# A two-layer kernel with 16 adapters on one core: sums of norms, hits, PSUM banks, masks and fetches rearranged

## The chip, the cores and the metric

The kernel runs on one core of a Trainium2 chip. The metric is the device time of one execution in microseconds (us), as the median over several runs. All arithmetic is float32, or float32 split into a rounded part and a remainder for the large products.

## The reference, cut to what matters

`x` has 64 sequences of 32 rows of 512. `codebook` has 64 values, `ids` gives each sequence one of 16 adapters.

```
delta = lora_B @ lora_A * 0.5
cb = codebook / max(|codebook|, 1e-8);  thresholds = (cb[:-1] + cb[1:]) * 0.5
norm = (w0 + delta) / exp(scale_log)            # scale per row of w0 and group of 128 columns
w = ((cb[searchsorted(thresholds, norm)] - norm) + norm) * exp(scale_log) + delta
x1 = x + x @ w.T                                # layer 0
out = x1 + x1 @ W1[ids].T                       # layer 1, one 512 x 512 matrix per sequence
```

The thresholds aren't sorted; the search is the binary one of six levels. So the kernel finds the intervals that this search can reach (up to 64 steps), keeps the 8 largest in a fast path and has a loop for more, which these inputs don't enter.

## The kernel before

Every large product is three products: rounded by rounded, remainder by rounded and rounded by remainder; "high" and "low" name the rounded part and the remainder. The identity is added into the weights, so that the residual needs no addition.

**Fetches.** From the 64 ids VectorE makes ranks, TensorE the order, and ScalarE writes `order_i` (L592). The sequences are then fetched in that order, 64 KB each, with addresses from registers, into four chunks of 16 slots (`gather`, L290). SyncE fetches chunk 0, slots 12 to 15 of chunk 1, and chunks 2 and 3 (L344 to L347); ScalarE's queue fetches slots 0 to 11 of chunk 1 between its masks.

**Weights of layer 0**, in four row blocks m of 128 outputs. TensorE makes delta as four float32 products of 64 rows each (`delta_of`, L949), each of which shows as two instructions. VectorE adds w0 and multiplies by 1/scale (`normalise`, L841, two operations) for m = 0 and 2; GpSimd does it for m = 1 and 3 (L445) from ScalarE's copy of delta, and ScalarE copies the result into PSUM (`norm_copy`, L616). Then ScalarE makes eight masks, Relu of norm minus step (`masks_of`, L546), and VectorE picks with eight `copy_predicated` (`pick`, L822) a value into q, which GpSimd has filled with a first value (`first_q`, L429). Four VectorE operations finish the block (`finish_block`, L853), ScalarE rounds it (`w0_high`, L560), VectorE makes the remainder (`w0_low`, L862). The values for the picks come from eight `hit` operations on VectorE (L781).

**Halves of x.** Chunks 0 and 2 are rounded by ScalarE (`x_high`, L556, 1 operation), chunks 1 and 3 by GpSimd, and GpSimd makes all remainders (`x_low`, L434).

**Layer 0** on TensorE is 16 groups (m, c) of 12 products of 128 x 512, in the order of `L0_ORDER` (L55). A group writes the PSUM bank of its chunk (c = 3: one bank per m) and waits until ScalarE has evicted the bank's earlier group (`x1_out`, L564). ScalarE's order is written out by hand (L628 to L700): masks, evictions, roundings, and the issue of the first w1 loads behind evictions. Its engine and each other one works strictly in its written order.

**Layer 1** is 23 tiles of 128 rows, 12 products each. VectorE splits the rows (L901), TensorE multiplies (L1027), ScalarE evicts (L588) and GpSimd stores with an indirect DMA (L492). The 16 matrices w1 stream through a ring of 8 slots; each gets the identity, a rounding on ScalarE (L582) and a remainder on VectorE (L283).

## Time and profile before

| what | us |
|---|---|
| median of 3 runs (lowest to highest) | 153.32 (152.67 to 155.25) |
| the profiled execution, own time | 154.11 |
| its span in the profile | 152.3 |
| TensorE busy | 126.9 (83%) |
| VectorE busy | 114.3 (75%) |
| ScalarE busy | 89.4 (59%) |
| GpSimd busy | 78.3 (51%) |

The span is what the trace shows, from the first instruction to the last; the profiled execution's own time is 1.8 us longer. The share of TensorE is an average over two halves, which the rows below tell apart. In rows, PE is TensorE, DVE VectorE, ACT ScalarE, POOL GpSimd and SP SyncE; a "q" behind a name is the engine's sequencer, and L981 is line 981 of the kernel. All float32 products count as `MATMUL`; those on the rounded parts take one instruction.

### The profile page before, as it was taken

Reading aid. Unit: us, or ns where it says so; the run is one execution under the profiler, and the core shown is the slowest. Engines: PE = TensorE matmul, PEld = TensorE weight load, DVE = VectorE, ACT = ScalarE, POOL = GpSimd, SP = SyncE. Lnnn points to the kernel's source line nnn. Section 1 sums busy time; section 2 is a strip of 40 time slices with the busy share of each in tenths; the row PEclk is TensorE's granted clock in tenths of the full one; section 3 lists DMA queues with packets and bytes.
Section 4 is the critical chain, followed back from the end, with each engine's and each line's share of the span. In section 5 each row is a group of like instructions: output and inputs, shape, how many; then the busy total and the mean of one; then the engine's idle time right before and its main releaser. Section 6 shows DMA issues by size and latency. Waiting matters only on the chain.

```text
span 152.3 us, 2866 instructions
## 1 busy us (share of the span) xinstructions
PE 126.9 (83%) x526; PEld 101.0 (66%) x527; DVE 114.3 (75%) x182; ACT 89.4 (59%) x146; POOL 78.3 (51%) x74
## 2 busy tenths in 40 slices
PE   0199607739990999999999998999999999999980
PEld 0199505426770777777778776887888888868850
DVE  0689989894989628396499559678989979999910
ACT  2359899909966247767366083299718268573111
POOL 7715999796999940000000026436525654867920
PEclk9999999995997589999999999999999999999999
DMA  0956789896986000003980659999974820030232
GB/s 9 258 166 168 206 153 292 227 338 148 357 283 237 11 0 0 0 0 112 355 362 2 224 179 322 409 326 408 421 299 125 314 99 17 35 138 17 73 119 73
DMA packets 14829, 27.72 MB, mean 182 GB/s; under 512 B 2560, under 2 KB 10752, under 8 KB 12768
## 3 DMA queue, kind: packets, MB, share of 16 engines
q10 hardware_dynamic: 4320, 17.89, 33.2%
q1 hardware_dynamic: 8528, 4.84, 11.5%
q0 software_dynamic: 1968, 4.85, 9.5%
q14 instruction: 10, 0.08, 0.2%
q8 instruction: 3, 0.05, 0.1%
HBM read 23.38 MB, written 6.03 MB: 193 GB/s over the span
## 4 chain that ended last, share of the span: by engine, by line
PE 61%; SPq 12%; issue 8%; DVE 8%; DMA 6%; DVEq 1%; ACT 1%; ACTq 0%
PE ps L1027 38%; PE ps L981 17%; SPq L293 10%; DVE q L827 4%; PE ps_n L981 4%; DMA raw<-x_t 3%; DMA ids_row<-ids 3%; PE ps_w L981 2%; SPq L286 2%; ACT tile_parts L562 1%; DVE tile_parts L907 1%; DVEq L932 1%; DVE tile_parts L909 1%; DVE ps_n L860 0%; DVE ps_n L858 0%
## 5 line engine op out<-in xcount | busy, mean ns | idle before, releaser
L1027 PE MATMUL ps<-pairs,tile_parts 128*128 x276 | 64.2, 391 | 1.3 <-issue 0.8
L492 POOL DMA_INDIRECT result<-w_sb,row_now x21 | 33.5, 1597 | 57.3 <-issue 44.6
L1027 PEld LDWEIGHTS ps<-pairs,tile_parts 128*128 128x128 f32 x276 | 51.4, 188 | 13.9 <-issue 3.4
L981 PE MATMUL ps<-pairs,tile_parts 128*128 128x512 f32 x156 | 43.6, 443 | 13.3 <-ACT tile_parts L562 6.4
L981 PEld LDWEIGHTS ps<-pairs,tile_parts 128*128 128x128 f32 x156 | 32.9, 214 | 23.6 <-ACT tile_parts L562 7.2
L283 DVE TENSOR_TENSOR pairs<-raw,pairs 128x2048 fp32r<-128x2048 f32 x16 | 36.5, 2285 | 0.1
L588 ACT ACTIVATE w_sb<-ps x23 | 13.8, 598 | 31.1 <-PE ps L1027 26.2
L582 ACT ACTIVATE pairs<-raw 128x2048 fp32r<-128x2048 f32 x16 | 30.6, 1915 | 2.4 <-DVE raw L279 1.7
L827 DVE COPY_PREDICATED q<-x,ps_v 128x512 f32<-128x512 uint16 x32 | 23.6, 738 | 4.9 <-ACT x L553 4.0
L283 POOL TENSOR_TENSOR pairs<-raw,pairs 128x2048 fp32r<-128x2048 f32 x4 | 18.2, 4562 | 1.6 <-ACT pairs L558 1.5
L909 DVE TENSOR_TENSOR tile_parts<-x,tile_parts (+1 forms) x23 | 16.0, 696 | 3.9 <-DVE tile_parts L907 3.3
L571 ACT ACTIVATE x<-ps 128x512 f32<-128x512 f32 x13 | 7.9, 609 | 10.8 <-PE ps L981 10.8
L907 DVE CAST tile_parts<-x (+1 forms) x23 | 9.8, 427 | 5.6 <-issue 3.5
L279 DVE TENSOR_TENSOR raw<-raw,ident 128x512 f32<-128x512 f32 x12 | 8.2, 687 | 3.7 <-DMA raw<-w_t 3.7
L553 ACT ACTIVATE x<-ps_n,neg_steps 128x512 bf16<-128x512 f32 x16 | 9.9, 703 | 0.0
L558 ACT ACTIVATE pairs<-raw 128x2048 fp32r<-128x2048 f32 x2 | 3.8, 1910 | 4.1 <-DMA raw<-x_t 4.1
L981 PE MATMUL ps_n<-pairs,tile_parts 128*128 128x512 f32 x24 | 5.8, 400 | 0.0
L989 PE MATMUL ps_v<-at_slot,i_less 64*1 64x64 f32 x2 | 0.4, 285 | 6.1 <-DVE at_slot L754 6.1
L981 PEld LDWEIGHTS ps_n<-pairs,tile_parts 128*128 128x128 f32 x24 | 4.5, 188 | 1.2
L279 POOL TENSOR_TENSOR raw<-raw,ident 128x512 f32<-128x512 f32 x4 | 5.0, 1279 | 0.0
L553 ACT ACTIVATE x<-ps_w,neg_steps 128x512 bf16<-128x512 f32 x8 | 5.0, 709 | 0.0
L553 ACT ACTIVATE x<-ps,neg_steps 128x512 bf16<-128x512 f32 x8 | 4.9, 701 | 0.2 <-DVE ps L851 0.2
(142 smaller groups left out, 97.2 us busy)
## 6 DMA issues: line engine op xcount, KB each, us to landing
raw<-w_t ACTq DMA_DIRECT2D x16, 1024.0 KB, 6.9
raw<-x_t SPq DMA_DIRECT2D x52, 64.0 KB, 2.5
raw<-x_t ACTq DMA_DIRECT2D x12, 64.0 KB, 2.5
raw<-scales SPq DMA_DIRECT2D x2, 256.0 KB, 4.6
w_sb<-w SPq DMA_DIRECT2D x2, 256.0 KB, 5.0
raw<-scales POOLq DMA_DIRECT2D x1, 512.0 KB, 6.1
w_sb<-w POOLq DMA_DIRECT2D x1, 512.0 KB, 7.1
result<-w_sb SPq DMA_DIRECT2D x6, 64.0 KB
```

The lines of the kernel that those rows point to most:

```text
L279: return engine.tensor_tensor(d, d, eye, ALU.add)
L283: return engine.tensor_tensor(lo, landing(s), hi.bitcast(F32), ALU.subtract)
L293: eng.dma_start(x_block(c, j), x[bass.ds(b, 1)].rearrange("a p n -> p (a n)")).then_inc(x_in[c], 16)
L492: g.indirect_dma_start(rows, bass.IndirectOffsetOnAxis(row_now[:, h:h + 1], 0), y[:, h, :], None, bounds_check=B * S - 1, oob_is_err=False ...
L553: activation(masks[:, n % MASKS, :], norms[m], ACT.Relu, bias=neg_steps[:, r:r + 1]).then_inc(mask_ready, 1)
L582: activation(ring_slot(a)[0], landing(a), ACT.Copy).then_inc(w_hi_ready, 1)
L588: activation(y[:, at, :], ps_y[:, at, :], ACT.Copy).then_inc(y_ready, 1)
L827: v.copy_predicated(q[:, m, :], masks[:, n % MASKS, :].bitcast(U16), val[:, r:r + 1].broadcast_to([P, D])).then_inc(picked, 1)
L907: v.tensor_copy(hi, rows).then_inc(tile_hi_ready, 1)
L909: v.tensor_tensor(lo, rows, hi.bitcast(F32), ALU.subtract).then_inc(tile_ready, 1)
L981: last = mm(bank(m, c), w[:, m, k * P:(k + 1) * P], cols[:, :, k, :], start=(n == 0 and k == 0), stop=(n == 2 and k == K - 1))
L1027: last = mm(ps_y[:, h, :], xs[:, h, k * P:(k + 1) * P], pairs[:, bass.ds(at + (low + k * D), D)], start=(n == 0 and k == 0), stop=(n == 2 ...
```

## The change

TensorE makes w0 + delta for blocks 0 and 1: four products of 2 x identity (`twice`, made by ScalarE) with w0, and the four of lora on top in the same bank (`sum_of`); VectorE then needs one operation for the norm. Blocks 2 and 3 are normalised by VectorE with two operations, GpSimd and `norm_copy` drop out. Delta itself is still made for all four blocks: 0 and 1 before the list products, 2 behind `sum_of(1)`, 3 inside layer 0, between the halves of group (0,1). The eight `hit` operations become one VectorE operation that fills a 64 x 8 matrix and one product with ones. The six levels of the search use one VectorE operation each in place of two, on limits kept side by side (one negated). VectorE makes the norm of block m + 1 before the remainder of block m. The banks of layer 0 are taken in turn, four of them, and a group waits for the eviction of the fourth group before it; (0,3) moves behind (3,2). ScalarE makes all eight masks of a block in one go, ahead of the evictions, rounds x only for chunk 0, and its copy of delta 2 stands ahead of that rounding. GpSimd fetches slots 0 to 7 of chunk 1 and w0's blocks 1 to 3 (one load), and rounds chunks 1 to 3. SyncE issues ids_row first, fetches 56 slots with four addresses loaded at a time, and then issues the first four w1 loads.

```diff
-ACT_SLOTS = 12
-POOL_NORMS = (1, 3)
-POOL_CHUNKS = (1, 3)
-ACT_CHUNKS = (0, 2)
+POOL_SLOTS = 8
+POOL_CHUNKS = (1, 2, 3)
+ACT_CHUNKS = (0,)
+SUMS = 2
+LOADED = 4
...
-L0_ORDER = (("all", 0, 0), ("all", 0, 1), ("all", 1, 0), ("all", 1, 1), ("all", 0, 2), ("all", 1, 2), ("all", 2, 0),
-            ("all", 2, 1), ("all", 2, 2), ("all", 0, 3), ("all", 3, 0), ("all", 3, 1), ("all", 3, 2), ("all", 1, 3),
-            ("all", 2, 3), ("all", 3, 3))
+L0_ORDER = (("all", 0, 0), ("high", 0, 1), ("delta", K - 1), ("low", 0, 1), ("all", 1, 0), ("all", 1, 1),
+            ("all", 0, 2), ("all", 1, 2), ("all", 2, 0), ("all", 2, 1), ("all", 2, 2), ("all", 3, 0),
+            ("all", 3, 1), ("all", 3, 2), ("all", 0, 3), ("all", 1, 3), ("all", 2, 3), ("all", 3, 3))
...
-        deltas = (ps_w[:, :], ps_n[:, 0, :], ps_n[:, 1, :], ps0[:, 3, :])
-        norms = (ps0[:, 1, :], ps_w[:, :], ps_n[:, 0, :], ps_n[:, 1, :])
-        last_banks = (ps0[:, 3, :], ps_w[:, :], ps_n[:, 0, :], ps_n[:, 1, :])
+        deltas = (ps0[:, 0, :], ps_n[:, 0, :], ps_n[:, 1, :], ps0[:, 3, :])
+        norms = (ps_w[:, :], ps_n[:, 0, :], ps_n[:, 1, :], ps0[:, 3, :])
+        banks = (ps0[:, 0, :], ps0[:, 1, :], ps0[:, 2, :], ps_w[:, :])
         def bank(m, c):
-            return last_banks[m] if c == CHUNKS - 1 else ps0[:, c, :]
+            return banks[GROUPS.index((m, c)) % len(banks)]
...
             for j, b in zip(range(begin, end), batches):
-                eng.dma_start(x_block(c, j), x[bass.ds(b, 1)].rearrange("a p n -> p (a n)")).then_inc(x_in[c], 16)
+                eng.dma_start(x_block(c, j), x[bass.ds(b, 1)].rearrange("a p n -> p (a n)")).then_inc(
+                    x_in_pool if eng is nc.gpsimd else x_in[c], 16)
+        def gather_all(eng, c, begin, end):
+            for j in range(begin, end, LOADED):
+                gather(eng, c, j, j + LOADED, order_of(eng, c, j, j + LOADED))
...
+        def wait_x(eng, c):
+            eng.wait_ge(x_in[c], 16 * (CB - (POOL_SLOTS if c == 1 else 0)))
+            if c == 1:
+                eng.wait_ge(x_in_pool, 16 * POOL_SLOTS)
...
+            load_w0(sp, 0, 0, 1)
             load_scale(sp, 0, 0, 1)
-            load_w0(sp, 0, 0, 1)
+            sp.dma_start(cb_in_col[:, :], codebook.rearrange("(n a) -> n a", a=1)).then_inc(cb_col_in, 16)
             sp.wait_ge(cb_in, 16)
             load_scale(sp, 1, 1, 2)
-            load_w0(sp, 1, 1, 2)
             sp.wait_ge(order_ready, 1)
-            gather(sp, 0, 0, CB, order_of(sp, 0, 0, CB))
-            gather(sp, 1, ACT_SLOTS, CB, order_of(sp, 1, ACT_SLOTS, CB))
+            gather_all(sp, 0, 0, CB)
+            gather_all(sp, 1, POOL_SLOTS, CB)
             for c in (2, 3):
-                gather(sp, c, 0, CB, order_of(sp, c, 0, CB))
+                gather_all(sp, c, 0, CB)
+            for a in range(FIRST):
+                load_w(sp, a)
...
-            pool.wait_ge(last_val_ready, 1)
+            pool.wait_ge(hits_ready, 1)
+            load_w0(pool, 1, 1, K)
+            pool.wait_ge(order_ready, 1)
+            batches = order_of(pool, 1, 0, POOL_SLOTS)
+            gather(pool, 1, 0, 1, batches)
+            pool.wait_ge(base_ready, 1)
             first_q(0)
+            gather(pool, 1, 1, 2, batches[1:])
             pool.wait_ge(ends_ready, 1)
             g.tensor_scalar(past[:, :], i_tile[:, :], end_col[:, 0:1], None, ALU.is_ge).then_inc(past_ready, 1)
             pool.wait_ge(pos_ready, 1)
             g.tensor_scalar(at_pos[:, :], i_slot[:, :], pos[:, 0:1], None, ALU.is_equal).then_inc(at_pos_ready, 1)
+            gather(pool, 1, 2, POOL_SLOTS, batches[2:])
             first_q(1)
-            normalise(1)
+            first_q(2)
             delta_one(0)
-            first_q(2)
+            load_scale(pool, 2, 2, K)
             first_q(3)
-
-            pool.wait_ge(x_in[0], 16 * CB)
-            load_scale(pool, 2, 2, K)
-            load_w0(pool, 2, 2, K)
             g.memset(x1[:, :, B * S:], 0.0)
+            delta_one(1)
+            delta_one(2)
             x_low(0)
-            delta_one(1)
             x_low(1)
-            delta_one(2)
+            delta_one(3)
             x_low(2)
-            normalise(3)
-            delta_one(3)
-            eye(0)
-            eye(1)
             x_low(3)
-            eye(2)
-            eye(3)
+            for a in range(FIRST):
+                eye(a)
...
             scales_out(0, 0, 1)
-            act.wait_ge(order_ready, 1)
-            batches = order_of(act, 1, 0, ACT_SLOTS)
+            act.wait_ge(steps_ready, 1)
+            link(activation(neg_steps[:, :], steps[:, 0:KEEP], ACT.Copy, scale=-1.0))
+            act.wait_ge(val_ready, 1)
+            activation(base[:, :], val[:, KEEP:KEEP + 1], ACT.Copy).then_inc(base_ready, 1)
+            masks_of(0, 0, 1)
             act.wait_ge(ends_ps_ready, 1)
...
             activation(pos[:, :], pos_ps, ACT.Identity, bias=rank[:, 0:1]).then_inc(pos_ready, 1)
...
+            masks_of(0, 1, 4)
             delta_out(0)
-            act.wait_ge(steps_ready, 1)
-            masks_and_gather(0, 3)
+            masks_of(0, 4, 6)
             delta_out(1)
+            masks_of(0, 6, KEEP)
             scales_out(1, 1, 2)
-            masks_and_gather(3, KEEP)
+            delta_out(2)
             x_high(0)
-            gather(act, 1, KEEP, ACT_SLOTS, batches[KEEP:])
-            norm_copy(1)
-            masks_of(1, 0, 2)
-            delta_out(2)
             w0_high(0)
-            delta_out(3)
-            masks_of(1, 2, 5)
+            masks_of(1, 0, KEEP)
             act.wait_ge(lists_ready, 1)
             activation(row_i[:, 0:MAX_TILES], row_ps, ACT.Identity, scale=float(S),
                        bias=row_base[:, 0:1]).then_inc(row_ready, 1)
-            masks_of(1, 5, KEEP)
+            x1_out(0, 0)
             scales_out(2, 2, K)
-            x1_out(0, 0)
-            load_w(0)
-            x_high(2)
+            delta_out(3)
             w0_high(1)
-            masks_of(2, 0, 4)
+            masks_of(2, 0, KEEP)
             x1_out(0, 1)
-            load_w(1)
-            masks_of(2, 4, KEEP)
             x1_out(1, 0)
-            load_w(2)
-            norm_copy(3)
             x1_out(1, 1)
-            load_w(3)
-            masks_of(3, 0, 2)
             w0_high(2)
-            masks_of(3, 2, 4)
+            masks_of(3, 0, KEEP)
             x1_out(0, 2)
-            masks_of(3, 4, 6)
             x1_out(1, 2)
-            masks_of(3, 6, KEEP)
             x1_out(2, 0)
-            w_high(0)
             x1_out(2, 1)
-            w_high(1)
             w0_high(3)
             x1_out(2, 2)
-            x1_out(0, 3)
-            w_high(2)
+            w_high(0)
             def last_of_chunk(c):
                 x1_out(K - 1, c)
-                act.wait_ge(x1_ready, evicted[0])
-                act.sem_inc(y_ready, 1)
-                load_w(FIRST + c)
+                load_w(act, FIRST + c)
             def rows_done(n):
                 act.wait_ge(x1_ready, evicted[0])
                 act.sem_inc(x1_rows, n)
+                act.sem_inc(y_ready, 1)
             last_of_chunk(0)
-
+            w_high(1)
+            last_of_chunk(1)
+            w_high(2)
+            last_of_chunk(2)
+            x1_out(0, 3)
             rows_done(1)
             w_high(3)
-            last_of_chunk(1)
-            last_of_chunk(2)
-            w_high(4)
             x1_out(1, 3)
             rows_done(1)
-            w_high(5)
+            w_high(4)
             x1_out(2, 3)
             rows_done(1)
-            last_of_chunk(3)
+            w_high(5)
+            x1_out(3, 3)
             rows_done(MAX_TILES - 3)
+            load_w(act, RING - 1)
...
             link(v.max(steps[:, 0:KEEP], key[:, :]))
-            v.tensor_scalar(neg_steps[:, :], steps[:, 0:KEEP], -1.0, None, ALU.mult).then_inc(steps_ready, 1)
-
...
+            dve.sem_inc(steps_ready, 1)
+            v.tensor_scalar(step_hit[:, :], steps[0:NC, 0:KEEP], key_of[:, 0:1], cb_of[:, 0:1], ALU.is_equal,
+                            ALU.mult).then_inc(hits_ready, 1)
...
             def normalise(m):
-                dve.wait_ge(delta_ps, m + 1)
-                dve.wait_ge(w0_in[min(m, 2)], 16)
-                if m >= 1:
+                if m < SUMS:
+                    dve.wait_ge(sum_ps, m + 1)
+                    dve.wait_ge(inv_ready, m + 1)
+                    v.scalar_tensor_tensor(norms[m], norms[m], 0.5, inv_scale[:, m, :], ALU.mult,
+                                           ALU.mult).then_inc(norm_ready, 1)
+                else:
                     dve.wait_ge(delta_ready, m + 1)
-                v.scalar_tensor_tensor(norms[m], deltas[m], 0.5, w0_sb[:, m, :], ALU.mult,
-                                       ALU.add).then_inc(sum_dve, 1)
-                dve.wait_ge(inv_ready, min(m + 1, 3))
-                dve.wait_ge(sum_dve, m // 2 + 1)
-                v.tensor_tensor(norms[m], norms[m], inv_scale[:, m, :], ALU.mult).then_inc(norm_dve, 1)
+                    dve.wait_ge(w0_in[1], 16)
+                    link(v.scalar_tensor_tensor(norms[m], deltas[m], 0.5, w0_sb[:, m, :], ALU.mult, ALU.add))
+                    dve.wait_ge(inv_ready, 3)
+                    v.tensor_tensor(norms[m], norms[m], inv_scale[:, m, :], ALU.mult).then_inc(norm_ready, 1)
...
             normalise(0)
-            steps_n = values()
+            unused_n = dve.value_load(n_unused_i[0:1, 0:1], min_val=0, max_val=NC)
+            dve.wait_ge(val_ready, 1)
+            dve.wait_ge(last_val_ready, 1)
             for m in range(K):
                 start_block(m)
-                if m in POOL_NORMS:
-
-                    pick(m, 0, 1)
-                    if m == 1:
-                        lists()
-                    w0_low(m - 1)
-                    pick(m, 1, KEEP)
-                else:
-                    pick(m, 0, KEEP)
+                pick(m, 0, 1)
+                if m == 1:
+                    lists()
+                pick(m, 1, KEEP)
                 further_steps(m)
                 finish_block(m)
-                if m == 1:
-                    normalise(2)
-                    w0_low(1)
-            w0_low(K - 1)
+                if m + 1 < K:
+                    normalise(m + 1)
+                w0_low(m)
...
+            def lora_of(to, m, start):
+                for k in range(K):
+                    cols = slice(k * P, (k + 1) * P)
+                    last = mm(to[:, cols], la[:, cols], lb[:, m * P:(m + 1) * P], start=start and k == 0,
+                              stop=k == K - 1)
+                return last
             def delta_of(m):
+                lora_of(deltas[m], m, True).then_inc(delta_ps, 1)
+            def sum_of(m):
+                pe.wait_ge(w0_in[m], 16)
+                for k in range(K):
+                    cols = slice(k * P, (k + 1) * P)
+                    mm(norms[m][:, cols], twice[:, :], w0_sb[:, m, cols], start=k == 0, stop=False)
                 if m == 0:
                     pe.wait_ge(lora_in, 32)
-                for k in range(K):
-                    cols = slice(k * P, (k + 1) * P)
-                    last = mm(deltas[m][:, cols], la[:, cols], lb[:, m * P:(m + 1) * P], start=True, stop=True)
-                last.then_inc(delta_ps, 1)
+                lora_of(norms[m], m, False).then_inc(sum_ps, 1)
             def layer0(part, m, c):
+                n = GROUPS.index((m, c))
                 if part != "low":
                     pe.wait_ge(w0_hi_ready, m + 1)
-                    earlier = [n for n in range(len(GROUPS)) if GROUPS[n][1] == c and c < CHUNKS - 1 and n < GROUPS.index((m, c))]
-                    if earlier:
-                        pe.wait_ge(x1_ready, earlier[-1] + 1)
-                    elif c == 1:
-                        pe.wait_ge(w0_ready, 1)
-                    elif c == 2:
+                    if n == 0:
+                        pe.wait_ge(delta_ready, 1)
+                    elif n == 2:
                         pe.wait_ge(lists_ready, 1)
                         pe.wait_ge(row_ready, 1)
-                    elif c == 3:
-                        pe.wait_ge(delta_ready, K)
+                    elif n >= len(banks):
+                        pe.wait_ge(x1_ready, n - len(banks) + 1)
...
-            delta_of(0)
+            pe.wait_ge(twice_ready, 1)
+            sum_of(0)
+            pe.wait_ge(last_val_ready, 1)
+            pe.wait_ge(hits_ready, 1)
+            mm(val[:, 1:KEEP + 1], ones[:, :], step_hit[:, :], start=True, stop=True).then_inc(val_ready, 1)
-            for m in range(1, K):
-                delta_of(m)
+            delta_of(0)
+            delta_of(1)
-            for step in L0_ORDER:
-                layer0(*step)
+            pe.wait_ge(delta_ready, 2)
+            sum_of(1)
+            delta_of(2)
+            for part, *at in L0_ORDER:
+                if part == "delta":
+                    delta_of(*at)
+                else:
+                    layer0(part, *at)
```

## Rows read from the trace of the kernel before

**Rows 1.** The chain that ended last: start us, length us, what; layer 0's end

```profile
28.98 5.02 DMA raw<-x_t
...
46.89 0.61 ACT tile_parts L562
...
49.23 25.44 PE ps L981 x96
74.68 2.84 PE ps_w L981 x12
...
83.20 2.72 PE ps L1027 x12
```

**Rows 2.** Timeline of PE, 0 to 60: start, length, operation, count, idle before

```profile
7.44 2.07 PE L954 MATMUL ps_w<-lora 64*128 64x128 f32 x8 [0.94 <-DMA lora<-lora_bt]
...
10.27 3.78 PE L954 MATMUL ps_n<-lora 64*128 64x128 f32 x16
...
15.87 1.91 PE L1008 MATMUL ps<-at_pos,q 64*128 64x28 f32 x8
23.85 4.73 PE L981 MATMUL ps<-pairs,tile_parts 128*128 128x512 f32 x12 [6.07 <-ACT tile_parts L562]
29.63 2.13 PE L981 MATMUL ps<-pairs,tile_parts 128*128 128x512 f32 x8 [1.05 <-POOL pairs L437]
34.17 1.97 PE L981 MATMUL ps<-pairs,tile_parts 128*128 128x512 f32 x4 [2.41 <-POOL pairs L283]
...
49.23 11.01 PE L981 MATMUL ps<-pairs,tile_parts 128*128 128x512 f32 x35 [3.43 <-issue]
```

**Rows 3.** Windows of line 981: length, PE, PEld busy, PEclk, DMA share, GB/s

```profile
34.10:36.20 2.10, 1.97 (x4) 1.06 (x4) 0.55 0.56 140
```

**Rows 4.** Timeline of DVE: picks, first finishing operation, w0_low

```profile
13.92 6.09 DVE L827 COPY_PREDICATED q<-x,ps_v 128x512 f32<-128x512 uint16 x8
20.28 0.69 DVE L855 TENSOR_TENSOR q<-q,ps 128x512 f32<-128x512 f32 x1 [0.27 <-DVE q L827]
...
36.44 0.69 DVE L865 TENSOR_TENSOR tile_parts<-ps_w,tile_parts 128x512 fp32r<-128x512 f32 x1 [2.00 <-ACT tile_parts L562]
```

**Rows 5.** DMA issues: count, KB each, median us from issue to landing

```profile
w_sb<-w SPq DMA_DIRECT2D x2, 256.0 KB, 5.0
w_sb<-w POOLq DMA_DIRECT2D x1, 512.0 KB, 7.1
```

**Rows 6.** Timeline of ACT: rounding of a chunk, four masks

```profile
18.85 1.91 ACT L558 ACTIVATE pairs<-raw 128x2048 fp32r<-128x2048 f32 x1 [0.44 <-DMA raw<-x_t]
...
36.31 2.42 ACT L553 ACTIVATE x<-ps_n,neg_steps 128x512 bf16<-128x512 f32 x4
```

**Rows 7.** Timeline of POOL

```profile
10.78 0.61 POOL L432 COPY q<-step_cb 128x512 f32<-128x512 f32 x1 [3.49 <-DVE more_hit L782]
...
19.13 0.81 POOL L325 DMA_DIRECT2D raw<-scales  x1 [0.30 <-DMA raw<-x_t]
19.95 0.57 POOL L329 DMA_DIRECT2D w_sb<-w  x1
...
21.43 4.55 POOL L283 TENSOR_TENSOR pairs<-raw,pairs 128x2048 fp32r<-128x2048 f32 x1
...
27.59 1.89 POOL L437 CAST pairs<-raw 128x2048 fp32r<-128x2048 f32 x1 [1.19 <-DMA raw<-x_t]
```

**Rows 8.** Windows: length, busy of PE, PEld, DVE, ACT, POOL, then PEclk, DMA

```profile
10.70:12.90 2.20, 2.20 (x12) 2.20 (x12) 1.84 (x7) 1.57 (x6) 2.07 (x4) 1.00 0.49 132
17.20:21.40 4.20, 0.57 (x3) 0.45 (x3) 3.79 (x6) 3.60 (x5) 3.89 (x7) 1.00 0.67 157
```

**Rows 9.** Groups by form: line, engine, operation, names, count | busy us, mean ns

```profile
L492 POOL DMA_INDIRECT result<-w_sb,row_now x21 | 33.5, 1597 | 57.3 <-issue 44.6 <-ACT row_now L589 7.2 <-DMA result<-w_sb,row_now 3.2
...
L427 POOL TENSOR_TENSOR raw<-raw,ident 128x128 f32<-128x128 f32 x4 | 1.8, 458 | 0.0
```

**Rows 10.** Timeline of SP: the fetches of x

```profile
8.11 31.04 SPq L293 DMA_DIRECT2D raw<-x_t  x52
```

More of the change, by code:

```diff
@@ L157, in adapter_mlp @@
         row_base = sb("row_base", [P, 1])
-        ones = sb("ones", [B, B])
+        ones = sb("ones", [B, P])
         i_row = sb("i_row", [B, NC])
@@ L785, in values @@
[L785 to L797 removed]
+                at, mid = limits[:, :, :], thr[:, :, :]
@@ new lines, in _ @@
+                at = bass.AP(at.tensor, at.offset, [list(at.ap[0]), [NC + half, 2], [2 * half, nodes], [1, half]])
+                mid = bass.AP(mid.tensor, mid.offset + half - 1,
+                              [list(mid.ap[0]), [NC, 2], [2 * half, nodes], [0, half]])
+                link(v.tensor_tensor(at, at, mid, ALU.min))
+            link(v.scalar_tensor_tensor(unused[:, 0:NC - 1], limits[:, 1, 0:NC - 1], -1.0, limits[:, 0, 0:NC - 1],
+                                        ALU.mult, ALU.is_ge))
@@ L818, in start_block @@
             def start_block(m):
-                wait_norm(dve, m)
                 dve.wait_ge(q_ready, m + 1)
@@ L831, in further_steps @@
             def further_steps(m):
-                with dve.If(steps_n > KEEP):
+                with dve.If(unused_n < NC - KEEP):
                     if m == 0:
@@ L966, in layer0 @@
                         pe.wait_ge(lists_ready, 1)
                         pe.wait_ge(row_ready, 1)
-                    elif c == 3:
-                        pe.wait_ge(delta_ready, K)
+                    elif n >= len(banks):
+                        pe.wait_ge(x1_ready, n - len(banks) + 1)
                     wait_x_high(pe, c)
-                parts = {"high": (0, 1), "low": (2,), "all": (0, 1, 2)}[part]
-                for n in parts:
-                    w, low = ((w0_hi, 0), (w0_lo, 0), (w0_hi, ROW))[n]
-                    if n == 1:
+                for i in {"high": (0, 1), "low": (2,), "all": (0, 1, 2)}[part]:
+                    w, low = ((w0_hi, 0), (w0_lo, 0), (w0_hi, ROW))[i]
+                    if i == 1:
```

139 lines of the change are left out of this document (53 added, 86 removed).

## The prediction

> **What bounds the kernel now.** I read the chain of waits first, then TensorE's timeline with its waits, then the other engines at those places. The reader is to see two halves in the chain [rows 1]: from 83.20 us on TensorE multiplies tile after tile until the end, and that half (layer 1) is its own bound. Before it stand the 16 groups of layer 0, 12 products each, 2.84 us a group at full pace [rows 1], so 45.4 us of work; but they begin at 23.85 and end at 83.20, 59.4 us later. The missing 14 us are in TensorE's timeline [rows 2]: a first group at 4.73 us, idle stretches of 1.05, 2.41 and 3.43 us and smaller ones, and products at half pace after the long ones. The granted clock was 0.55 (partly at 1.2 GHz) in the stretch after the 2.41 us of idling [rows 3], where four products took 1.97 us instead of 0.95; after 3.43 us of idling 35 products took 11.01 us instead of 8.3. The 3.43 us are the kernel's own order: group (1,2) needs bank 2, whose eviction stands on ScalarE behind masks and a w0 rounding that waits for VectorE (46.89 in [rows 1]).
>
> So the time falls by what layer 0's end moves ahead of 83.20, and by nothing else: I find no edit to layer 1's loop, which lasts 69.1 us from there to the end of the span.
>
> **VectorE's chain for w0.** Each of four blocks needs: w0_low 0.7, eight picks with their gap 6.4 (13.92 to 20.28), four finishing operations of 0.69, with gaps 2.9, and for the next block's norm two such operations, 1.5 [rows 4]; then ScalarE's rounding, 0.6 [rows 1]. Together 11.5 us a block. Before, block 0's rounding ends at 23.8, and (3,0) was reached late by TensorE, not by w0. Now the groups (0,3), (1,3), (2,3) no longer stand between, and with the bank waits gone TensorE comes to (3,0) early, so this chain sets the end.
>
> **Part by part.**
>
> *Front of VectorE and the DMA order.* ids_row issued first, six steps on limits in one operation instead of two, seven hits replaced by one product: the picks of block 0 can begin as soon as norm 0 is made. Norm 0 itself now needs 16 short product instructions instead of 8 (each float32 product is two): eight with w0 and 2 x identity, eight of lora. One over 64 rows costs 0.24 to 0.26 us (2.07 for 8, 3.78 for 16, [rows 2]). One over 128 rows isn't in the trace; bounds are half of that and the 0.39 of the first large group (4.73 for 12); I take 0.24, the nearest shape. w0's first part is issued at about 1.9 and lands 5.0 later [rows 5], 6.9. Then 16 x 0.24 gives 10.75, and norm 0 is ready at about 11.5, with one VectorE operation. Masks and picks run from 12.4; ScalarE puts the small list copies between. Picks end near 19.2 instead of 20.0 and w_eff of block 0 near 22.3: 0.8 us ahead.
>
> *But TensorE's front is now a chain.* In its order: 10.75; hits product 0.25 and the small ones 0.76 (9.51 to 10.27), 11.8; two delta products of 8, 3.78, 15.6; the list products, 1.91 and 0.25, 17.75; sum_of(1), 16 products, 21.6; delta_of(2), 8, 23.5 [rows 2]. ScalarE waits for that one in delta_out(2) (0.6, 24.1), and only behind it stand x_high(0) (1.91, [rows 6]) and w0_high(0): 26.6. Before, x_high(0) began at 18.85 and w0_high(0) ended at 23.8. So the first group of layer 0 starts 2.8 us later, though its weights are ready at 22.3, and VectorE idles from 23.0 to 26.6 before w0_low(0) and the picks of block 1. This is the term that eats most of the gain.
>
> *Then the chain.* 26.6 + 0.7 + 6.5 + 2.9 = 36.7, w_eff of block 1; norm 2 at 38.2; block 2 ends 11.5 later, norm 3 at 49.7; + 0.7 + 6.4 + 2.9 + 0.6 = 60.3, w0_high(3). Norms 1 and 3 off GpSimd and the copies back through ScalarE: hidden, VectorE's 1.5 us for norm 3 is in the chain.
>
> *GpSimd.* From the hits (9.8; its first copy waited for one until 10.78, [rows 7]) it issues w0, fetches eight slots and does the small work: 2.07 for the four operations of 10.7 to 12.9 and 3.89 for the seven of 17.2 to 21.4 [rows 8], two more corrections of 0.46 [rows 9], 0.4 of waiting, and eight fetches. A fetch of 64 KB with an address from a register isn't in the trace. Bounds: the plain issues, 0.57 and 0.81 [rows 7], and the indirect one, 1.60 [rows 9]. I take 0.9, near the plain ones, with its share of address loads. Sum: 9.8 + 6.9 + 0.4 + 7.2 = 24.3. x_low(0) can't start before x_high(0), 26.0, so 1.7 us of slack. From there 4.55, then 1.89 + 4.55 for chunks 1 and 2 [rows 7]: lows at 30.6, 37.0, 43.5 (before 26.0, 34.1, 40.6).
>
> *SyncE.* 52 fetches took 31.0 us, 0.60 each with loads [rows 10]; now 56 from about 7.0: chunk 2's last at 30.9, chunk 3's at 40.4. With the 5.0 us of the slowest landing [rows 1] they are there at 35.9 and 45.4; GpSimd wants them at 37.0 and 43.5. Chunk 3 may cost GpSimd 2 us, which nobody waits for, as its groups are last. The four w1 loads, moved from ScalarE's queue behind all these, are issued near 42 and wanted at 58 and later: hidden.
>
> *TensorE in layer 0.* (0,0) at half pace from 26.6, its low part after 30.6; high of (0,1) after the cast at 32.5; delta 3, ScalarE's copy and w0_high(1) by 37.5, inside the 38.2 at which norm 2 is ready; (1,0) and (1,1) to 43.7, (0,2) to 46.5, (1,2), (2,0), (2,1) to 55.0. Banks in turn: (2,2) waits for the eviction of (0,2), which stands behind eight masks of block 3. Four masks take 2.42 [rows 6], so 49.7 + 4.8 + 0.6 = 55.1. (2,2) ends at 58.0. Then up to 2.3 us of idling for w0_high(3) at 60.3: what is late next. Seven groups follow, 19.9 us: 80.2. Does the clock fall in those 2.3 us? After 1.05 us of idling the next eight products kept full pace (2.13), after 2.41 they lost 1.0, after 3.43 they lost 2.7 [rows 2]. I take 1.0, the nearest row. Layer 0 ends at 81.2, 2.0 before the 83.2 of now.
>
> **Sum.** Span 152.3 - 2.0 = 150.3, with the 1.8 around it 152.1 against the profiled 154.11. The median is 153.32, so 151.3 us, 1.3% less. A measurement of this kernel can tell about 2% from no change, so this would be "the same". Own range of this case 150.0 to 152.8, from the clock (0 to 2.7) and the 0.5 us errors of the front.
>
> **Rivals.**
>
> A, *the front doesn't hold ScalarE, or the clock stays up* (0.25). If the float32 products run at half the 0.24, TensorE's front is over before ScalarE's masks are; w0_high(0) then follows w_eff at 22.9 and all moves 3.4 to 3.7 us ahead: 147.8. If only the clock holds, 80.2, 150.3; a backlog on TensorE, which shortens the idling, would do this at no price. For: VectorE is ready 3.6 us before it is let on. Against: all the short products of the front run at one pace, 0.24 to 0.26.
>
> B, *GpSimd's fetches are dear: slower* (0.13). Place: the eight fetches ahead of x_low(0). If each lasts 1.66, VectorE's step of 0.76 on top of 0.9, or the 1.60 of the indirect issue, GpSimd is ready at 30.4; lows at 34.9 and 41.4, the cast of chunk 1 at 36.8, high of (0,1) 38.7, delta 3 40.6, its copy and w0_high(1) 41.8. Norm 2 was ready at 38.2, so the chain moves 3.6 us: 60.3 becomes 63.9, layer 0 ends at 84.8 with the 1.0 for the clock, 1.6 later than now: 154.9. It starts to cost above 0.9 + (1.7 + 0.7)/8 = 1.2 us a fetch and makes the kernel slower than before above 1.45. For: nothing in the trace fetches this way, and the indirect issue lasts 1.60. Against: the two issues at 19.13 and 19.95 lasted 0.81 and 0.57 beside VectorE's picks and its subtraction. The Trainium skill, "SBUF — State Buffer", section "SBUF: two separate sides", says that GpSimd cannot write the descriptors of its DMAs while VectorE runs an operation in its 2-port mode, so that the transfer waits for VectorE's end; by that rule each fetch could wait for a pick, which is this rival, though those two issues speak against it for this kernel's picks.
>
> C, *w0's later parts are late* (0.12). 768 KB are now one GpSimd load issued at about 10.4; 512 KB took 7.1 to land [rows 5]. At 17.5 it is just in time for sum_of(1) at 17.75; if the x fetches beside it stretch it by 2 us, everything behind sum_of(1) moves by 2: 153.3, no change.
>
> **How the numbers follow.** Forecast 151.3 (0.50), A 147.8 to 150.3 (0.25), B 154.9 (0.13), C 153.3 (0.12). The 2% bounds are 150.25 and 156.4. Faster by over 2%: A but for its end, and the fast edge of the forecast, 0.33. Slower by over 2%: only B with fetches dearer still, or B and C together, 0.08. The same: 0.59. Range 147.9 to 155.0.
>
> **What would show it.** Right: sum_of(1) ends near 21.6, delta_out(2) near 24, w0_high(0) at 26 to 27 with VectorE idle before w0_low(0); fetches on GpSimd near 0.9; x_low(0) waiting for ScalarE's x_high(0); no bank wait of 3.4 us; TensorE idle about 2 us before (3,0), waiting for the rounding of block 3; layer 1 from 80 to 82 and then 69 us. Wrong: w0_high(0) before 24 (A), GpSimd still fetching at 26 (B), sum_of(1) waiting for a DMA (C), or layer 1 longer than 69 us, which nothing above foresees.

## The result and the profile after

The median went from 153.19 us (20 runs, 151.28 to 155.25) to 153.77 us (20 runs, 153.25 to 156.6). The ratio after to before is 1.0095, with a 95% interval of 1.0066 to 1.0124: slower by about 1%, inside the 2% that were called "the same", and on the other side of no change than the forecast of 151.3. The ratio leaves out the executions in the chip's slower state (over 1.5% above the fastest), of which there were more before than after, and is larger than the 1.004 of the two medians. The profiled execution after took 154.54 us with a span of 152.8, against 154.11 and 152.3 before; the spans of all 20 executions after lie between 151.6 and 154.9. TensorE's granted clock (1.00 is full speed) was 1.00 on average in two of the 20, and these took 153.25 and 153.52 us: a full clock alone doesn't bring the forecast.

TensorE's timeline after (start, length, operation, count, idle before) answers to [rows 2] and to the last two steps of [rows 1]:

```profile
7.63 2.05 PE L934 MATMUL ps_w<-w_sb,twice 128*128 128x128 f32 x8 [0.92 <-DMA w_sb<-w]
9.61 2.07 PE L922 MATMUL ps_w<-lora 64*128 64x128 f32 x8
...
18.40 2.07 PE L934 MATMUL ps_n<-w_sb,twice 128*128 128x128 f32 x8
20.40 3.78 PE L922 MATMUL ps_n<-lora 64*128 64x128 f32 x16
27.15 3.78 PE L960 MATMUL ps<-pairs,tile_parts 128*128 128x512 f32 x8 [2.97 <-ACT tile_parts L566]
...
37.79 5.57 PE L960 MATMUL ps<-pairs,tile_parts 128*128 128x512 f32 x16 [1.33 <-POOL pairs L292]
...
60.91 5.95 PE L960 MATMUL ps<-pairs,tile_parts 128*128 128x512 f32 x24 [0.51 <-ACT tile_parts L566]
...
80.89 2.89 PE L1018 MATMUL ps<-pairs,tile_parts 128*128 x12
86.11 20.87 PE L1018 MATMUL ps<-pairs,tile_parts 128*128 x84 [2.33 <-DVE tile_parts L879]
```

Read it from the bottom. Layer 1 begins at 80.89. In the same view of the kernel before it began at 83.03:

```profile
83.03 11.38 PE L1027 MATMUL ps<-pairs,tile_parts 128*128 x48
```

So layer 0's end did move ahead, by 2.14 us. (The 83.20 of [rows 1] is the modelled end of the last product of layer 0, 0.17 us behind the start of the next one.) But after the 12 products of the first tile TensorE stands 2.33 us and waits for VectorE's split of the second tile (L879). Before, the second tile followed the first at once. The windows of layer 1 (length, PE, PEld, DVE, ACT, POOL busy, then PEclk, DMA share, GB/s), the whole and the 15.5 us behind the wait:

```profile
80.90:152.80 71.90, 65.13 (x277) 52.55 (x275) 54.78 (x66) 35.55 (x58) 29.65 (x21) 0.98 0.52 190
86.10:101.60 15.50, 15.49 (x62) 12.69 (x62) 9.55 (x14) 7.25 (x12) 5.31 (x5) 0.89 0.75 269
```

And the same two of the kernel before, to set beside them (the first leaves out 0.17 us of layer 1):

```profile
83.20:152.30 69.10, 64.03 (x276) 51.04 (x275) 52.40 (x64) 34.98 (x57) 33.55 (x21) 1.00 0.54 198
85.90:101.40 15.50, 15.01 (x66) 12.08 (x66) 10.21 (x16) 7.77 (x14) 5.36 (x4) 1.00 0.86 315
```

Layer 1 lasts 71.9 us where it lasted 69.3 from 83.03 on: 2.6 more. 2.33 of it is the wait. Behind it the granted clock was 0.89 where it had been 1.00, and over the whole of layer 1 TensorE was busy about 0.9 us longer for the same products (65.13 against 64.03 and the 0.17 left out). (The later gaps give some back: one of 0.55 us after, and before four of 0.45, 0.19, 0.20 and 0.39.) So -2.1 for layer 0 and +2.6 for layer 1 make the +0.5 of the span.

Why the split is late stands on the two engines behind it. ScalarE after, the end of the front and the way into layer 1:

```profile
24.22 0.60 ACT L548 ACTIVATE raw<-ps_n 128x512 f32<-128x512 f32 x1 [4.61 <-PE ps_n L922]
24.71 1.90 ACT L562 ACTIVATE pairs<-raw 128x2048 fp32r<-128x2048 f32 x1
26.51 0.59 ACT L566 ACTIVATE tile_parts<-ps_w 128x512 fp32r<-128x512 f32 x1
...
72.57 0.60 ACT L575 ACTIVATE x<-ps 128x512 f32<-128x512 f32 x1 [2.24 <-PE ps L960]
73.43 1.92 ACT L585 ACTIVATE pairs<-raw 128x2048 fp32r<-128x2048 f32 x1 [0.26 <-ACT x L575]
```

VectorE after:

```profile
14.17 6.08 DVE L799 COPY_PREDICATED q<-x,ps_v 128x512 f32<-128x512 uint16 x8 [1.69 <-POOL q L449]
...
27.13 0.69 DVE L839 TENSOR_TENSOR tile_parts<-ps_w,tile_parts 128x512 fp32r<-128x512 f32 x1 [2.76 <-ACT tile_parts L566]
...
75.38 2.29 DVE L292 TENSOR_TENSOR pairs<-raw,pairs 128x2048 fp32r<-128x2048 f32 x1 [3.16 <-ACT pairs L585]
...
84.46 0.42 DVE L877 CAST tile_parts<-x  x1
85.03 0.69 DVE L879 TENSOR_TENSOR tile_parts<-x,tile_parts  x1 [0.16 <-DVE tile_parts L877]
```

`w_high(3)`, the rounding of the fourth w1 matrix, stands in ScalarE's order behind the eviction of group (0,3), and the change moved (0,3) behind (3,2). So ScalarE idles 2.24 us until that group is done, evicts it at 72.57, and rounds at 73.43; VectorE idles 3.16 us for it before its remainder at 75.38, and everything in its order behind, the split of the second tile included, comes after. In the kernel before, `w_high(3)` began at 70.27, and the split stood at the same moment for another reason. ScalarE's queue and ScalarE before, then VectorE before:

```profile
69.75 0.33 ACTq L531 DMA_DIRECT2D raw<-w_t  x1
70.27 1.92 ACT L582 ACTIVATE pairs<-raw 128x2048 fp32r<-128x2048 f32 x1 [0.64 <-ACT x L571]
```

```profile
74.62 0.69 DVE L279 TENSOR_TENSOR raw<-raw,ident 128x512 f32<-128x512 f32 x1 [3.70 <-DMA raw<-w_t]
...
84.30 0.42 DVE L907 CAST tile_parts<-x  x1
84.88 0.69 DVE L909 TENSOR_TENSOR tile_parts<-x,tile_parts  x1 [0.16 <-DVE tile_parts L907]
```

There VectorE had waited 3.70 us for a w1 matrix to land (the fifth, issued at 69.75 behind the eviction of (3,0)), and split the second tile from 84.30 to 85.57. It cost nothing, as TensorE came for that tile only at 83.20 + 2.72 = 85.9 [rows 1]. It was also just in time: after, TensorE starts at 86.11, 0.4 us behind the split's end at 85.72, so the 0.3 us between 85.57 and 85.9 are hardly slack. After, the DMA wait is gone and a wait for the rounding has its place, the split stands at 84.46, and TensorE comes for it at 83.8.

The parts that the prediction priced, first on GpSimd, then in the DMA issues (there: count, KB each, us to landing):

```profile
12.77 0.58 POOL L302 DMA_DIRECT2D raw<-x_t  x1 [0.71 <-issue]
13.35 0.63 POOL L449 COPY q<-base 128x512 f32<-128x512 f32 x1
...
15.35 3.27 POOL L302 DMA_DIRECT2D raw<-x_t  x6
...
26.69 4.56 POOL L292 TENSOR_TENSOR pairs<-raw,pairs 128x2048 fp32r<-128x2048 f32 x1 [1.34 <-ACT pairs L562]
```

```profile
w_sb<-w POOLq DMA_DIRECT2D x1, 768.0 KB, 5.7
...
w_sb<-w SPq DMA_DIRECT2D x1, 256.0 KB, 5.3
```

Six fetches took 3.27 us, 0.55 each, while VectorE's picks ran from 14.17 to 20.25.

### The profile page after: what moved, and what is told of

It reads as the page before. It is cut to its first block, busy times and chain, and to the rows that moved or that the text cites. A ratio compares the mean times of both kernels' runs of the same rounds, so it can differ in the third digit from the quotient of the medians.

```text
span 152.8 us, 2919 instructions
## 1 busy us (share of the span) xinstructions
PE 132.9 (87%) x560; PEld 107.3 (70%) x561; DVE 114.5 (75%) x163; ACT 87.4 (57%) x146; POOL 75.6 (49%) x79
## 4 chain that ended last, share of the span: by engine, by line
PE 58%; DVE 14%; issue 8%; ACT 7%; POOL 4%; DMA 3%; DVEq 3%; SPq 1%; ACTq 0%; POOLq 0%
PE ps L1018 37%; PE ps L960 7%; DVE q L799 5%; ACT x L557 4%; PE ps_n L922 4%; DMA w_sb<-w 3%; POOL pairs L292 3%; PE ps L922 2%; PE ps_w L960 2%; PE ps_w L934 1%; PE ps_n L934 1%; PE ps_w L922 1%; ACT pairs L585 1%; POOL pairs L454 1%; PE ps L992 1%
## 5 line engine op out<-in xcount | busy, mean ns | idle before, releaser
L1018 PEld LDWEIGHTS ps<-pairs,tile_parts 128*128 128x128 f32 x276 | 52.7, 192 | 15.3 <-issue 4.3
L501 POOL DMA_INDIRECT result<-w_sb,row_now x21 | 29.6, 1412 | 59.8 <-issue 32.2
L960 PE MATMUL ps<-pairs,tile_parts 128*128 128x512 f32 x144 | 39.1, 429 | 5.9 <-ACT tile_parts L566 3.5
L960 PEld LDWEIGHTS ps<-pairs,tile_parts 128*128 128x128 f32 x144 | 28.9, 204 | 15.1 <-ACT tile_parts L566 4.2
L585 ACT ACTIVATE pairs<-raw 128x2048 fp32r<-128x2048 f32 x16 | 30.6, 1914 | 1.2 <-DVE raw L288 0.7
L879 DVE TENSOR_TENSOR tile_parts<-x,tile_parts (+1 forms) x23 | 15.9, 692 | 3.4 <-DVE tile_parts L877 2.5
L960 PE MATMUL ps_w<-pairs,tile_parts 128*128 128x512 f32 x48 | 12.0, 400 | 0.0
L960 PEld LDWEIGHTS ps_w<-pairs,tile_parts 128*128 128x128 f32 x48 | 9.0, 188 | 2.3
L575 ACT ACTIVATE x<-ps 128x512 f32<-128x512 f32 x12 | 6.9, 622 | 4.5 <-PE ps L960 4.3
L922 PE MATMUL ps_n<-lora 64*128 64x128 f32 x24 | 5.7, 424 | 0.0
L454 POOL CAST pairs<-raw 128x2048 fp32r<-128x2048 f32 x3 | 5.7, 1886 | 0.0
L922 PEld LDWEIGHTS ps_n<-lora 64*128 64x128 f32 x24 | 5.3, 328 | 0.2 <-issue 0.2
```

What stands on the lines that cost most here:

```text
L501: g.indirect_dma_start(rows, bass.IndirectOffsetOnAxis(row_now[:, h:h + 1], 0), y[:, h, :], None, bounds_check=B * S - 1, oob_is_err=False ...
L585: activation(ring_slot(a)[0], landing(a), ACT.Copy).then_inc(w_hi_ready, 1)
L879: v.tensor_tensor(lo, rows, hi.bitcast(F32), ALU.subtract).then_inc(tile_ready, 1)
L922: last = mm(to[:, cols], la[:, cols], lb[:, m * P:(m + 1) * P], start=start and k == 0, stop=k == K - 1)
L960: last = mm(bank(m, c), w[:, m, k * P:(k + 1) * P], cols[:, :, k, :], start=(i == 0 and k == 0), stop=(i == 2 and k == K - 1))
L1018: last = mm(ps_y[:, h, :], xs[:, h, k * P:(k + 1) * P], pairs[:, bass.ds(at + (low + k * D), D)], start=(n == 0 and k == 0), stop=(n == 2 ...
```

## The experiments

The theory: the gain of layer 0 is real, and it is lost because the roundings of w1 hang behind evictions that now come later. The rivals: the front of TensorE (the price that was forecast) is all there is and layer 1's length is a matter of the clock; or the second norm on TensorE eats what the rest gains. "Tile 2" is the second tile of layer 1. Each experiment is an edit of the kernel after, if nothing else is said, and each ratio is to the kernel before on the same chip, with its 95% interval; the after kernel has 1.0095. The expectations call the runs by names: e1_round_early is experiment 1, e3_both is 4, e6_first_q_early is 6, e7 is 7, and e8_both_again is 8.

**1. The three roundings ahead of the three evictions** (`w_high(3)` in front of `x1_out(0, 3)`, and the next two likewise).

```diff
+            w_high(3)
             x1_out(0, 3)
             rows_done(1)
-            w_high(3)
+            w_high(4)
             x1_out(1, 3)
             rows_done(1)
-            w_high(4)
+            w_high(5)
             x1_out(2, 3)
             rows_done(1)
-            w_high(5)
             x1_out(3, 3)
```

> Changed kernel with ScalarE's roundings of w1[3], w1[4], w1[5] each moved one step up, ahead of the evictions of (0,3), (1,3), (2,3). Theory 1 (the entry to layer 1 is late on VectorE, because these roundings stand behind evictions and the split of tile 2 stands behind the remainders): the 2.33 us wait before tile 2 goes, layer 0 still ends at 80.9, layer 1 takes 69 to 69.5 us instead of 71.9, the kernel is 2.3 to 2.8 us faster than the changed one, about 151.2, 1% under the kernel before. Theory 2 (w1 lands too late, being fetched behind all of x): nothing moves by more than 0.3 us. Theory 3 (only the late start of layer 0 costs): no gain either.

Measured: 151.03 us, ratio 0.9936 (0.9899 to 0.9974), 1.6% less than the kernel after. TensorE, VectorE and the window of layer 1 in this run:

```profile
61.15 5.95 PE L960 MATMUL ps<-pairs,tile_parts 128*128 128x512 f32 x24 [2.01 <-ACT tile_parts L566]
...
81.14 22.18 PE L1018 MATMUL ps<-pairs,tile_parts 128*128 x96
```

```profile
72.41 2.29 DVE L292 TENSOR_TENSOR pairs<-raw,pairs 128x2048 fp32r<-128x2048 f32 x1
...
81.49 0.42 DVE L877 CAST tile_parts<-x  x1
```

```profile
81.10:149.30 68.20, 63.62 (x277) 51.45 (x275) 51.65 (x64) 34.92 (x57) 32.88 (x21) 1.00 0.55 201
```

Layer 0 ends at 81.14, about as after (80.89). The remainder starts at 72.41 with no gap, the split 3 us sooner, 96 products run in one go, the clock is 1.00, and layer 1 lasts 68.2 us. By the ratios the gain over the kernel after is 2.4 us, as expected; the two spans shown, 152.8 and 149.3, differ by more, as this one execution kept a full clock. With these three roundings moved the change gains, but less than was forecast of it: 0.6% under the kernel before and not 1.3%. That the median of 151.03 is so near the forecast of 151.3 is the chip's doing, on which the kernel before stood at 152.37.

**2. The opposite**: `w_high(3)` behind `x1_out(1, 3)`, `w_high(4)` behind `x1_out(2, 3)`, `w_high(5)` behind `x1_out(3, 3)`.

> The opposite of e1_round_early: the same three roundings of w1 one step later than in the changed kernel, behind the evictions of (1,3), (2,3), (3,3). Theory 1: each step is one group of layer 0, 2.84 us, so tile 2's split comes 2.8 us later, the wait before tile 2 grows from 2.33 to 5.2 us (and the clock may fall after it), layer 0 still ends at 80.9, and the kernel is 2.5 to 4 us slower than the changed one, ratio to the kernel before 1.026 to 1.035. If something else holds tile 2 (w1's landing, PSUM), less than 1 us.

Measured: 158.33 us, ratio 1.0318 (1.0253 to 1.0384). TensorE's timeline:

```profile
60.84 7.46 PE L960 MATMUL ps<-pairs,tile_parts 128*128 128x512 f32 x24 [2.00 <-ACT tile_parts L566]
...
83.42 3.03 PE L1018 MATMUL ps<-pairs,tile_parts 128*128 x12 [0.93 <-ACTq L665]
...
90.42 62.49 PE L1018 MATMUL ps<-pairs,tile_parts 128*128 x264 [3.97 <-DVE tile_parts L879]
```

The wait for the split grows from 2.33 to 3.97 us, and the first tile waits too, 0.93: 4.9 us together, where 5.2 were expected. By the ratios the kernel is 2.2% slower than the kernel after, 3.4 us, inside what was expected. Not all of the added time is this: the 24 products at 60.84 took 7.46 us where experiment 1 did them in 5.95, at a clock that fell in one and not in the other behind the same 2.0 us of idling, 1.5 us more. TensorE begins tile 2 at 90.42 instead of 86.11, 4.3 us later, which is this 1.5 and one group of 2.84. The 1.5 comes ahead of any line that was moved and isn't the edit's. One step early, the order of the kernel after, and one step late together: 149.3, 152.8, 156.8 us of span, in the order of the roundings.

**3. ScalarE's x_high(0) and w0_high(0) ahead of its copy of delta 2** (and GpSimd's `delta_one(2)` behind `x_low(0)`). This takes the front of TensorE off the path without touching layer 1.

```diff
-            delta_out(2)
             x_high(0)
             w0_high(0)
-            masks_of(1, 0, KEEP)
+            masks_of(1, 0, 2)
+            delta_out(2)
+            masks_of(1, 2, KEEP)
```

> Changed kernel with ScalarE's rounding of x chunk 0 and of w0 block 0 ahead of its copy of delta 2, and GpSimd's correction of delta 2 behind its remainder of chunk 0. Step under test: sum_of(1) and delta_of(2) on TensorE hold ScalarE back, 3 us at the start of layer 0. If so, w0_high(0) ends at 24.4 instead of 27.1, layer 0 ends 2.6 us earlier, at 78.3. Theory 1: the roundings of w1 hang on the last groups of layer 0, so they move up too and the kernel gains 2.4 to 2.7 us over the changed one. Theory 2: layer 0 ends 2.6 us earlier but the wait at tile 2 grows by as much, no gain. If TensorE's front sets the start anyway (delta_of(2) ends at 24.2), the same 24.4.

Measured: 151.08 us, ratio 0.9931 (0.9902 to 0.996). TensorE's timeline:

```profile
24.42 7.19 PE L961 MATMUL ps<-pairs,tile_parts 128*128 128x512 f32 x20 [0.33 <-ACT tile_parts L566]
...
78.27 2.89 PE L1019 MATMUL ps<-pairs,tile_parts 128*128 x12
83.48 20.86 PE L1019 MATMUL ps<-pairs,tile_parts 128*128 x84 [2.33 <-DVE tile_parts L880]
```

Layer 0 begins 2.73 us sooner (27.15 to 24.42) and ends 2.62 us sooner, and the wait of 2.33 us is there again, to the hundredth. That is what one expects if the late split hangs on layer 0's own last groups: it moves with them. So the cost of TensorE's front was real and of the size forecast (2.8 us), and it isn't what made layer 1 longer.

**4. The edits of 1 and 3 together.**

> Both edits of the last two. Theory 1: they add up, 4.5 to 5.3 us faster than the changed kernel, 148.7, 3% faster than the kernel before; if VectorE's work between the last block of w0 and tile 2 becomes the bound, 1 us less. Theory 2: no more than 0.3 us.

Measured: 148.11 us, ratio 0.9735 (0.9706 to 0.9764). Layer 1 starts at 78.14 with 96 products in one go. The two effects add: 1.6% and 1.6% apart, 3.6% together, which is their sum within the intervals.

**5. One sum on TensorE in place of two** (`SUMS = 1`; block 1 is normalised by VectorE with two operations).

> Changed kernel with TensorE adding w0 and delta for block 0 alone; VectorE makes norm 1 from delta 1 with two operations. It takes 16 short products, 3.9 us, out of TensorE's front and adds 0.7 us on VectorE. If TensorE's front holds ScalarE, delta 2 is copied near 20.4, x_high(0) ends near 22.5, w0_high(0) follows w_eff at 24.4 instead of 27.1, and layer 0 ends 2.0 to 2.7 us earlier; the kernel gains as much (theory 1) or nothing (theory 2). If the second sum is worth its place, it is slower.

Measured: 151.91 us, ratio 1.0015 (0.9981 to 1.0048). TensorE's timeline:

```profile
24.37 7.17 PE L960 MATMUL ps<-pairs,tile_parts 128*128 128x512 f32 x20 [4.14 <-ACT tile_parts L566]
...
79.15 2.89 PE L1017 MATMUL ps<-pairs,tile_parts 128*128 x12
84.36 8.53 PE L1017 MATMUL ps<-pairs,tile_parts 128*128 x36 [2.33 <-DVE tile_parts L879]
```

Without `sum_of(1)` the first group starts 2.78 us sooner, at 24.37: a second way to the same place as experiment 3, which shows that it was the length of TensorE's front that ScalarE's copy of delta 2 waited for. Layer 0 ends 1.7 us sooner than after, 0.9 less than in experiment 3; norm 1 now takes VectorE one operation of 0.7 us more, which would be most of that. And the 2.33 us are there once more. By the ratios this is 0.8% less than the kernel after, about 1.2 us, where 2.0 to 2.7 were expected. So the rival that the second sum eats gain is true in part, through TensorE's front: without it the kernel is level with the one before, and the wait at tile 2 stays as it was.

**6. GpSimd's first fill of q ahead of the first fetch**, on top of experiment 4 (VectorE's picks waited 1.69 us for it).

> e3_both with GpSimd's first fill of q ahead of its address loads and its first fetch. Step under test: the picks of block 0 began at 14.17 and not at 12.4 as forecast, because q's first fill stood behind a DMA issue, the loads and a fetch. If so picks start 0.8 us earlier, w_eff of each block moves by 0.8, the idle 1.33 us before (3,0) shrinks to 0.5, and the kernel gains 0.6 to 0.9 us over e3_both, about 147.3. If TensorE's front (delta_of(2) ends at 24.2) sets the start of the chain, no gain.

Measured: 147.65 us, ratio 0.9715 (0.9664 to 0.9767). VectorE, then TensorE:

```profile
13.46 0.72 DVE L799 COPY_PREDICATED q<-x,ps_v 128x512 f32<-128x512 uint16 x1 [0.85 <-ACT x L556]
```

```profile
57.79 5.95 PE L960 MATMUL ps<-pairs,tile_parts 128*128 128x512 f32 x24 [0.56 <-ACT tile_parts L565]
...
77.77 22.22 PE L1018 MATMUL ps<-pairs,tile_parts 128*128 x96
```

The picks start 0.7 us sooner (13.46), but now wait for ScalarE's mask, and the end of layer 0 moves only 0.37 us. The span is 0.3 us less than in experiment 4, and the intervals of the two overlap: the expectation was too high, and a gain isn't shown.

**7. Group (0,3) ahead of (3,0)**, on top of experiment 4, with its eviction behind `w_high(0)`: it fills TensorE's idling before (3,0).

> e3_both with group (0,3) ahead of (3,0) again, as in the kernel before, with its eviction behind the rounding of w1[0]. It fills the 1.33 us in which TensorE waits for block 3. Layer 0 ends 1.3 us earlier, at 76.8. VectorE's remainders of w1 have 1.3 us of slack at tile 2 in e3_both, so that comes to its end: gain 0.8 to 1.3 us over e3_both, 147.0. If VectorE has no slack, the wait at tile 2 comes back and the gain is under 0.4.

Measured: 149.36 us, ratio 0.9808 (0.9774 to 0.9843): 0.8% slower than experiment 4, where it should have been faster. TensorE and VectorE:

```profile
76.59 2.89 PE L1019 MATMUL ps<-pairs,tile_parts 128*128 x12
...
81.80 59.03 PE L1019 MATMUL ps<-pairs,tile_parts 128*128 x252 [2.32 <-DVE tile_parts L880]
```

```profile
65.02 2.29 DVE L292 TENSOR_TENSOR pairs<-raw,pairs 128x2048 fp32r<-128x2048 f32 x1 [2.17 <-ACT pairs L585]
```

Layer 0 ends at 76.59 as expected, 1.55 us sooner. But (3,0) is done 1.3 us later than in experiment 4, its eviction with it, and `w_high(1)` stands behind that eviction; VectorE waits 2.17 us for this rounding, and the split of the second tile is late again. The expectation had counted 1.3 us of slack on VectorE as if its chain stood still, while the same edit moved this chain 1.3 us back: the mistake of the prediction made a second time.

**8. The edits of 6 and 7 together.**

> Both of the last two on top of e3_both. With (0,3) as a filler TensorE doesn't wait for block 3 any more, so the earlier picks help only through VectorE's chain to tile 2: 1.3 to 1.8 us over e3_both, 146.5, less than the sum of the two gains.

Measured: 148.31 us, ratio 0.9776 (0.9726 to 0.9826). Layer 0 ends at 75.42, the wait for the split is 2.32 us. By the ratios 0.6% slower than experiment 6 (the intervals overlap), where it should have been faster: a miss for the same reason.

**9. Experiment 8 with every rounding one eviction sooner**: `w_high(1)` to `w_high(5)` each ahead of the eviction that it stood behind, and `w_low(3)` on VectorE ahead of `eye(4)`.

```diff
-            last_of_chunk(0)
             w_high(1)
-            last_of_chunk(1)
+            last_of_chunk(0)
             w_high(2)
+            last_of_chunk(1)
+            w_high(3)
             last_of_chunk(2)
...
-            w_high(3)
+            w_high(4)
             x1_out(1, 3)
...
-            w_high(4)
+            w_high(5)
             x1_out(2, 3)
...
```

> e8_both_again with each rounding of w1[1] to w1[5] one eviction earlier than there and, on VectorE, the remainder of w1[3] ahead of the identity for w1[4] (which has to wait for that matrix to land). In e7 and e8 layer 0 ended at 76.6 and 75.4, but VectorE's remainders began later by the place of (0,3) in ScalarE's order and 2.3 us of waiting at tile 2 came back. Theory 1: VectorE runs the remainders without its gaps of 1.4, 0.55 and 0.3 us and splits tile 2 by 78.5 to 79; layer 0 ends at 75.5; the wait at tile 2 is 0 to 0.6, layer 1 takes 68.3 to 69.5 us: span 144 to 145, 145.5 to 146.5 in time, 4% under the kernel before. If VectorE's own work from block 3 to tile 2 is the bound, no faster than e6_first_q_early (147.65).

Measured: 146.45 us (145.8 to 147.26), ratio 0.9608 (0.9567 to 0.9648). VectorE, then TensorE:

```profile
59.92 9.08 DVE L292 TENSOR_TENSOR pairs<-raw,pairs 128x2048 fp32r<-128x2048 f32 x4 [1.67 <-ACT pairs L584]
```

```profile
75.19 2.89 PE L1017 MATMUL ps<-pairs,tile_parts 128*128 x12
78.25 8.66 PE L1017 MATMUL ps<-pairs,tile_parts 128*128 x36 [0.18 <-issue]
```

VectorE's four remainders, which waited 3.16 us for one rounding in the kernel after, run in 9.08 us without a gap, and the wait for the split is gone while layer 0 ends at 75.19. This version beats both kernels: 3.9% less than before, 4.8% less than after.

## Why the prediction was wrong

**Right: the price of TensorE's front.** On the way through layer 0: `sum_of(0)` ran from 7.63 to 11.7 (forecast 6.9 to 10.75, the landing took 5.3 and not 5.0); its 128-row products cost 2.05 / 8 = 0.26 each, as much as the 64-row ones (0.24 was taken). `sum_of(1)` and delta 2 ended at 24.2 (23.5), ScalarE's copy of it at 24.8 (24.1), `w0_high(0)` at 27.1 (26.6), and VectorE idled 2.76 us before `w0_low(0)`. Rounding of block 3 ended at 60.86 (60.3). Experiments 3 and 5 show the cause by removing it in two ways. With it, the first premise of rival A fell (the short products at half the price).

**Partly luck: the end of layer 0.** It was forecast 2.0 us ahead and came 2.14 ahead. Two errors of opposite sign stand in this: the chain for w0 came 0.6 us late, and the 1.0 us for the clock behind (3,0) wasn't paid, as seven groups from 60.91 on took 19.98 us, full pace. TensorE idled 0.51 us there and not 2.3, because products at a lower pace at 37.79 (16 in 5.57 us, 4.05 in experiments 1 and 2) had left it a backlog, and the wait for block 3 hid that loss. This is the second half of rival A, "a backlog on TensorE, which shortens the idling, would do this at no price".

**A miss without a price: the start of the picks.** The picks of block 0 started at 14.17, not at 12.4, because GpSimd filled q only behind the w0 issue, its address loads and a fetch. That is an error of 1.8 us in a step, and it cost nothing, as VectorE then idled for ScalarE anyway; in experiment 6, where that idling is gone, 0.7 us of it moved the end of layer 0 by 0.37.

**Rivals B and C are out.** A fetch on GpSimd took 0.53 to 0.60 us (0.9 taken, 1.2 as the price from which it costs), with 0.71 of address loads once; `x_low(0)` waited for ScalarE's `x_high(0)`, as forecast. Six of them ran beside VectorE's picks and took 0.55 on average; the first, before the picks, took 0.58. The Trainium skill, "SBUF — State Buffer", section "SBUF: two separate sides", has GpSimd locked out of writing descriptors while VectorE is in a 2-port operation; no run shows whether these picks, with float32 data and a 16-bit mask, are one, and the trace shows no fetch of 0.55 us held for a pick of 0.76. From issue to landing GpSimd's eight fetches took 3.2 us at the median and SyncE's 56 took 2.0; nothing here tells why, and nothing waited for them. The 768 KB of w0 landed in 5.7 us, sooner than the 512 KB of before, and `sum_of(1)` began right behind the list products at 18.40.

**Wrong: "I find no edit to layer 1's loop, which lasts 69.1 us from there to the end of the span".** The sentence is true of the loop and false of what feeds it. The sum took layer 1's length as fixed and let its start move by 2 us. Layer 1's second tile needs VectorE's split, this stands in VectorE's order behind remainders, these behind ScalarE's roundings of w1, and those behind evictions of layer 0, and two of the edits in the diff touched this very order: (0,3) moved behind (3,2), and the roundings with respect to the evictions. None of the prediction's steps followed ScalarE and VectorE past 60.3 us. The term was put at nothing and is +2.6 us (2.33 waiting, about 0.9 of clock behind it, less some small gaps), and it turned a forecast 2.0 us gain into a 0.5 us loss of span. Experiment 1 undoes it (layer 1 at 68.2 us), experiment 2 enlarges it, and 7 and 8 bring it back by another eviction. The place could be seen beforehand: in the kernel before the split ended at 85.57, 0.3 us ahead of TensorE, so of a shift of layer 0's end by 2 us the second tile could follow 0.3 at most, unless VectorE's own chain moved too. Whether it would have moved without the reordering isn't shown: the w1 load that it waited for was issued behind an eviction of layer 0 (69.75) and would have come sooner with it.

The list of signs did name "layer 1 longer than 69 us, which nothing above foresees"; it belonged among the rivals, with a price.

What stays open: why the clock falls behind one idling and not behind another of the same length. It is worth 0.9 to 1.5 us in single executions here, so differences of that size between two traces say little; the ratios rest on 4 to 22 executions of a kernel. The trace of the kernel before had a mean clock of 0.966 where most of its executions beside the experiments had 0.977, so part of the 2.1 us of layer 0 may be the clock of that one execution.

## What to carry to other kernels

Where a stage is said to move ahead as a whole, look on every engine for what it needs at its start, and ask how much earlier that was ready than it was used: the smallest such slack (0.3 us at most here) bounds the gain if that chain doesn't move along. When work is reordered, follow each engine whose order is written by hand through the reordered place: an operation that stands behind an eviction inherits every delay of the group that is evicted. Test a price by removing it in two ways and by enlarging it once; a wait that keeps its length to the hundredth while the whole stage moves (2.32 or 2.33 us in five kernels) hangs on that stage.
